# Two transformer blocks with conditioning on eight cores: where loads, gate rows, one head group's split, layer-1 modulation columns and the work behind the loop stand in the order

**Trace summary.** The page is one execution under the profiler, slowest core; times in us unless marked ns, Lnnn a source line. Parts: engine busy times, 40 slices in busy tenths (PEclk is TensorE's granted clock), DMA queues, the critical chain, the costliest instruction groups (busy, mean ns, idle before and its releaser), DMA issues.

```text
span 181.6 us, 3953 instructions; the slowest of 8 cores (176.9 to 181.6 us)
## 1 busy us (share of the span) xinstructions
PE 136.2 (75%) x1083; PEld 77.5 (43%) x1083; DVE 113.9 (63%) x307; ACT 81.6 (45%) x159; POOL 78.9 (43%) x201
## 2 busy tenths in 40 slices
PE   6638794876698988768999479839873059778994
PEld 2225562442333333423546355625442035443993
DVE  0075336687459999893834686355799998623552
ACT  3211342449858889672770014312577016561230
POOL 7150042887427766487760171010988930001200
PEclk9975999559879999996999978975999558999999
DMA  4864994511100111110000000700000000000000
GB/s 44 181 213 110 301 219 116 169 37 24 25 15 20 22 30 22 27 22 9 4 0 4 0 2 2 260 0 0 4 0 2 0 0 4 0 4 2 0 4 18
DMA packets 10813, 8.68 MB, mean 48 GB/s; under 512 B 5415, under 2 KB 9802, under 8 KB 10561
## 3 DMA queue, kind: packets, MB, share of 16 engines
q1 hardware_dynamic: 10647, 8.35, 17.5%
q10 hardware_dynamic: 144, 0.07, 0.9%
HBM read 7.29 MB, written 0.07 MB: 41 GB/s over the span
## 4 chain that ended last, share of the span: by engine, by line
PE 50%; DVE 18%; issue 13%; ACT 8%; DMA 5%; POOL 4%; DVEq 1%; ACTq 0%; POOLq 0%
PE ps L1114 7%; DVE qk L860 5%; DMA X<-in_x 5%; PE ps L1161 4%; PE ps L1096 4%; DVE nmx L785 4%; PE ps L990 3%; PE ps L1393 3%; ACT arena L546 3%; PE ps L999 3%; PE ps L1076 2%; PE ps L1362 2%; PE ps L1177 2%; PE ps L1287 2%; PE ps L1278 2%
## 5 line engine op out<-in xcount | busy, mean ns | idle before, releaser
L785 DVE TENSOR_REDUCE nmx<-ps 128x2 f32<-128x1024 f32 x32 | 38.3, 1219 | 9.3 <-PE ps L1076 9.0
L546 ACT ACTIVATE arena<-ps 128x512 f32<-128x512 f32 x64 | 34.8, 597 | 12.9 <-PE ps L1096 10.8
L319 POOL TENSOR_TENSOR rstd<-ve,minus_half 128x2 f32<-128x2 f32 (+1 forms) x7 | 4.9, 696 | 43.4 <-DVE ve L643 43.4
L1114 PE MATMUL ps<-arena,vS 128*32 128x256 f32 x256 | 19.4, 430 | 2.2 <-DVE o_tok L753 1.7
L962 PE MATMUL ps<-warm 128*128 128x512 bf16 x46 | 15.7, 490 | 1.6 <-DVE warm L720 1.6
L1076 PE MATMUL ps<-kqT 64*128 64x512 bf16 x64 | 14.0, 426 | 3.7 <-DVE nmx L785 3.1
L1096 PE MATMUL ps<-qmT,kqT 64*128 64x256 bf16 x128 | 13.7, 287 | 4.1 <-ACT arena L546 3.9
L490 ACT ACTIVATE hT<-ps,ab_b,ab_a 128x256 f32<-128x256 f32 (+1 forms) x6 | 3.3, 546 | 29.2 <-PE ps L970 13.9
L604 ACT ACTIVATE arena<-ps 128x1024 f32<-128x1024 f32 x8 | 8.1, 1024 | 13.5 <-PE ps L1287 13.5
L970 PE MATMUL ps<-cst,z 128*128 128x128 f32 x13 | 4.4, 360 | 11.8 <-DVE z L661 11.8
L389 POOL CAST qk<-nmx 128x2 bf16<-128x2 f32 x32 | 6.1, 192 | 15.4 <-DVE nmx L785 14.6
(11 more groups left out here) (188 smaller groups left out, 299.2 us busy)
## 6 DMA issues: line engine op xcount, KB each, us to landing
w<-in_w SPq DMA_DIRECT2D x1, 1296.0 KB, 19.2
w_m<-in_w SPq DMA_DIRECT2D x1, 1152.0 KB, 5.2
w_rest<-in_w_parts SPq DMA_DIRECT2D x1, 919.6 KB
w_m<-in_ada_cols SPq DMA_DIRECT2D x1, 870.0 KB, 8.7
qmT<-qk SPq DMA_TRANSPOSE x32, 2.2
wq_m<-in_wqkv SPq DMA_DIRECT2D x1, 432.0 KB, 9.6
arena<-in_ada_cols SPq DMA_DIRECT2D x1, 290.0 KB, 8.8
X<-in_x SPq DMA_DIRECT2D x2, 144.0 KB, 8.6
```

The costliest lines, as they stand in the source:

```text
L546: act.activation(prob0[:, g % NPROB, 2 * (n % 2) + hh, 2 * cp:2 * cp + 2, :].rearrange("p c q -> p (c q)"), ps[:, EX_BANK + v % NEX, :], A ...
L785: v.tensor_reduce(nmx[:, k, :], ps[:, b:b + 2, :], AX.X, ALU.max, negate=True).then_inc(a0["m_max"], 1)
L1114: last = mm(ps[RG * h:RG * (h + 1), PV_BANK, 0:SU], vS[:, hg, c, h, :], prob0[:, g % NPROB, h, c, :], start=(c == 0), stop=(c == T - 1), t ...
```

**Old kernel.**

| what | before |
|---|---|
| the profiled execution's own time | 183.11 us |
| span of the slowest core (all: 176.9 to 181.6) | 181.6 us |
| busy: TensorE (PE) / VectorE / ScalarE / GpSimd | 136.2 / 113.9 / 81.6 / 78.9 us |
| chain that ended last: PE / VectorE / issue / ScalarE / DMA / GpSimd | 50 / 18 / 13 / 8 / 5 / 4% |
| granted TensorE clock, 10 to 20 / 20 to 31 / 31 to 36 us | 0.66 / 1.00 / 0.54 |
| granted TensorE clock, 90 to 105 / 105 to 112 / 112 to 118 / 118 to 126 us | 1.00 / 0.76 / 1.00 / 0.63 |
| busy 36 to 60 us: PE / VectorE / ScalarE / GpSimd | 18.8 / 17.0 / 17.5 / 15.0 of 24 us |
| busy 60 to 90 us: PE / VectorE / ScalarE / GpSimd | 24.9 / 25.0 / 21.4 / 20.3 of 30 us |

**Computes.**

```python
def block0(x, c):                       # D = 144, 16 heads of 9
    mod = silu(c) @ ada_w + ada_b       # shift, scale, gate for attention and for the MLP
    sh_msa, sc_msa, g_msa, sh_mlp, sc_mlp, g_mlp = split(mod, 6)
    h = layer_norm(x) * (1 + sc_msa) + sh_msa
    x = x + g_msa * (softmax(q(h) @ k(h).T / 3) @ v(h) @ wo + wo_b)
    h = layer_norm(x) * (1 + sc_mlp) + sh_mlp
    return x + g_mlp * (gelu(h @ fc1_w + fc1_b) @ fc2_w + fc2_b)

def block1(x, c):                       # the same modulation with its own six columns
    x = x + g_msa * attention(modulate(norm(x)))
    xn = modulate(norm(x), sh_mlp, sc_mlp)
    top 2 of 4 experts by xn @ w_gate, softmax weights cw
    return x + g_mlp * sum_e cw[e] * (gelu(xn @ w1[e] + b1[e]) @ w2[e] + b2[e])
```

**Change tried.** Loads: x comes as one load with all four tiles of a partition side by side, behind the constants, which now carry the condition row; the q, k, v weights of the two layers are loaded apart, layer 1's late; other weights are laid out so that each partition's bytes are contiguous. Gate rows: from ahead of the loop into slots 1 to 4, into other banks. Head group 1: split by GpSimd in two token halves, the first as soon as the first half's q and k are there. Four warming matmuls ahead of the first projection are gone. All twelve layer-1 modulation columns stand in slots 14 to 25 (before: four in slots 20 to 23, eight behind the loop). Behind the loop the second half's last projection comes ahead of the first down products, and 21 warming matmuls are added in five places.

```diff
-KQ_SLOT = {2: 2, 3: 3, 6: 4, 7: 5, 9: 6, 10: 7}
+KQ_SLOT = {2: 2, 3: 3, 5: 4, 6: 5, 8: 6, 9: 7}
-COL_SLOT = 20
+COL_SLOT = 14
@@ sync
-            sp.dma_start(X[:, 0:TU, :], x[0:SU, :].rearrange("(c p) d -> p c d", p=P)).then_inc(s["x_in0"], 16)
-            sp.dma_start(X[:, TU:T, :], x[SU:S, :].rearrange("(c p) d -> p c d", p=P)).then_inc(s["x_in1"], 16)
             sp.dma_start(cst[:, :], consts).then_inc(s["consts_in"], 16)
+            sp.dma_start(X[:, :, :].rearrange("p t d -> p (t d)"), x).then_inc(s["x_in"], 16)
             sp.dma_start(ada_c0, ada_cols[:, 0:NMOD, :]).then_inc(s["ada0_in"], 16)
-            sp.dma_start(wq_m[:, :, :], wqkv.rearrange("l p f -> p l f")).then_inc(s["wq_in"], 16)
+            sp.dma_start(wq_m[:, 0, :], wqkv[:, 0, :]).then_inc(s["wq_in"], 16)
...
+            sp.dma_start(wq_m[:, 1, :], wqkv[:, 1, :]).then_inc(s["wq1_in"], 16)
@@ gpsimd
-            pool.wait_ge(s["qk_ev"], T)
-            pool.wait_ge(a0["spv"], U * NSPLIT)
-            g1, g2, g3 = [...]
-            split_begin(*g1)
-            split_middle(*g1)
-            max_parts(0)
-            split_end(*g1)
+            for u in range(U):
+                pool.wait_ge(s["qk_ev"], TU * (u + 1))
+                pool.wait_ge(a0["spv"], NSPLIT * (u + 1))
+                ts = norm_tiles(0, u)
+                split_group(pool, a0["spp"], NSPLIT * u, 1, ts, ts, sp_p)
+                pool.wait_ge(a0["spp"], NSPLIT * (u + 1))
+            g2, g3 = [...]
+            max_parts(0)
+            split_begin(*g2)
...
@@ scalar
-            act.dma_start(c_row[:, :], cond.partition_broadcast(P)).then_inc(s["cond_in"], 16)
             modulate(0, 0)
-            for t in range(TU):
-                qk_out(0, t)
             modulate(0, 1)
-            for t in range(TU, T):
+            for t in range(T):
                 qk_out(0, t)
             for t in range(T):
                 values_out(0, t)
-            (gate rows out, then)
-            for n in range(1, 4):
-                kq_out0(n)
+            kq_out0(1)
+            kq_out0(2)
+            kq_out0(3)
+            gates_out(0)
+            gates_out(1)
+            kq_out0(4)
@@ vector, in the loop
-                if COL_SLOT <= k < COL_SLOT + NMOD:
+                if COL_SLOT <= k < COL_SLOT + 3 * NMOD:
                     v.wait_ge(s["ada1_in"], 16)
                     column(NMOD + k - COL_SLOT)
@@ vector, behind the loop
-            columns(2)
-            modulation(2)
             heads_out(1, 3)
             outputs_copied(7)
             outputs0(7)
             last_heads_out(1, 4)
+            residual_proj(1)
+            stats(1, 1)
             residual_ffn(0)
             tile_sums(2, 0)
-            residual_proj(1)
-            stats(1, 1)
+            normalise(1, 1)
+            normalise_parts(1, 1)
...
@@ tensor, ahead of the loop
             transpose_main(0, 1)
-            keep_warm(3, 4)
...
             project_tails(0, 0)
+            project_values(0)
             project_main(0, 1)
             project_tails(0, 1)
             pe.wait_ge(s["cb_v"], 2)
-            project_values(0)
             project_values(1)
-            pe.wait_ge(s["qk_ev"], T)
-            pe.wait_ge(s["adag_in"], 32)
-            gate_rows(0)
-            gate_rows(1)
@@ tensor, in the loop
+                if k == 1:
+                    gate_main(0)
+                if k == 3:
+                    gate_tail(0)
+                if k == 4:
+                    gate_main(1)
+                    gate_tail(1)
@@ tensor, behind the loop
             project_first_heads0(1)
             outputs_to_tokens0(7)
+            pe.wait_ge(s["w_split"], 4 * FC1_PIECES)
+            up_tails(0)
+            transpose_last_heads0(1)
+            keep_warm(6, 2)
+            project_last_heads0(1)
             pe.wait_ge(s["gated"], GATED0)
             pe.wait_ge(s["ones_h"], 1)
             down(0)
-            transpose_last_heads0(1)
             down(1)
-            project_last_heads0(1)
+            keep_warm(6, 4)
             transpose_main(1, 1)
             transpose_parts(1, 1)
+            keep_warm(4, 2)
             up_main(1, range(NM0))
...
             down(2)
             down(3)
+            keep_warm(7, 10)
             transpose_main(2, 1)
+            keep_warm(7, 3)
             project_main(1, 1)
             project_tails(1, 1)
             keep_warm(1, 8)
```

More of the change, by code:

```diff
@@ L54 @@
 GATED = GATED0 + E // 2 + NM1 // 2
-CB_BANK, GATE_BANK = 5, (3, 2)
+CB_BANK, GATE_BANK = 5, (6, 4)
 Z_BANK = ((6, 7), (3, 3), (1, 3), (1,))
@@ L98, with two_blocks @@
 NHV = (1, 2)
-def two_blocks(nc, x, cond, consts, ada_cols, ada_gates, wqkv, w_tails, w_parts, wo, wo_tails, w1, w2, b2, out):
+def two_blocks(nc, x, consts, ada_cols, ada_gates, wqkv, w_tails, w_parts, wo, wo_tails, w1, w2_a, w2_last, w2_e, b2, out):
     ctx = ExitStack()
@@ L154, in two_blocks @@
         gates = sb("gates", [P, 4, D])
-        NC_ = (P, 8, 8, E, 4)
+        NC_ = (P, 8, 8, E, 4, D)
         cst = sb("cst", [P, sum(NC_)])
-        idf, ln_w, ln_b, gate_m, less = [cst[:, sum(NC_[:n]):sum(NC_[:n + 1])] for n in range(5)]
+        idf, ln_w, ln_b, gate_m, less, c_row = [cst[:, sum(NC_[:n]):sum(NC_[:n + 1])] for n in range(6)]
         ln_w = ln_w.rearrange("p (n k) -> p n k", n=4)
@@ L161, in two_blocks @@
         warm = sb("warm", [P, S], bf16)
-        c_row = sb("c_row", [P, D])
         silu_row = sb("silu_row", [P, D + 1])
@@ L190, in two_blocks @@
         psb = [ps[:, n, :].bitcast(bf16) for n in range(8)]
-        NAMES = """x_in0 x_in1 cond_in consts_in ada0_in ada1_in adag_in wq_in wt0_in wt1_in wf_in wt2_in w1_in w2_in
+        NAMES = """x_in consts_in ada0_in ada1_in adag_in wq_in wq1_in wt0_in wt1_in wf_in wt2_in w1_in w2_in
         wo_in we_in w2e_in out_done
@@ L283, in _ @@
             sp.dma_start(ada_gt[0:KT_, :], ada_gates[P:D + 1, :]).then_inc(s["adag_in"], 16)
[L284 to L288, removed]
+            sp.dma_start(wo_m[:, :, :], wo).then_inc(s["wo_in"], 16)
+            sp.dma_start(wo_t[:, :, :], wo_tails).then_inc(s["wo_in"], 16)
+            sp.dma_start(w2_0[:, 0:NM0 - 1, :], w2_a).then_inc(s["w2_in"], 16)
+            sp.dma_start(w2_0[0:R0 + 1, NM0 - 1, :], w2_last).then_inc(s["w2_in"], 16)
             sp.dma_start(w_rest[:, 0:W_GATE], w_parts[:, 0:W_GATE]).then_inc(s["wf_in"], 16)
@@ L292, in _ @@
             sp.dma_start(w_rest[:, W_GATE:], w_parts[:, W_GATE:]).then_inc(s["wt2_in"], 16)
-            sp.dma_start(w2_1[:, :, :], w2[HID + 1:, :].rearrange("(m p) d -> p m d", p=P)).then_inc(s["w2e_in"], 16)
+            sp.dma_start(wq_m[:, 1, :], wqkv[:, 1, :]).then_inc(s["wq1_in"], 16)
+            sp.dma_start(w_tail[0:RG, 3 * D:], w_tails[:, 3 * D:]).then_inc(s["wt1_in"], 16)
+            sp.dma_start(w2_1[:, :, :], w2_e).then_inc(s["w2e_in"], 16)
             sp.dma_start(b2_row[:, :, :].rearrange("p e d -> p (e d)"), b2.partition_broadcast(P)).then_inc(s["w2e_in"], 16)
@@ L346, in gate_products @@
             def gate_products(i):
+                if i:
+                    pool.wait_ge(s["gated"], i)
                 if i == 0:
@@ L411, in _ @@
             pool.wait_ge(s["ones_h"], 1)
-            pool.wait_ge(s["qk_ev"], T)
-            pool.wait_ge(a0["spv"], U * NSPLIT)
-            g1, g2, g3 = [(pool, a0["spp"], NSPLIT * (hg - 1), hg, range(T), range(T), sp_p) for hg in range(1, NHG)]
-            split_begin(*g1)
-            split_middle(*g1)
-            max_parts(0)
-            split_end(*g1)
[L421 to L441, removed]
             tail_rows(3 * D, NWT, 2)
@@ L448, in _ @@
                 pool.memset(below[:, e, 0:e], 1.0).then_inc(s["below_p"], 1)
+            for u in range(U):
[4 more added lines that the diff above has]
+                pool.wait_ge(a0["spp"], NSPLIT * (u + 1))
+            g2, g3 = [(pool, a0["spp"], NSPLIT * hg, hg, range(T), range(T), sp_p) for hg in range(2, NHG)]
+            max_parts(0)
+            split_begin(*g2)
+            max_parts(1)
+            split_middle(*g2)
+            max_parts(2)
+            split_end(*g2)
+            pool.wait_ge(a0["spp"], 3 * NSPLIT)
+            max_parts(3)
+            split_begin(*g3)
+            max_parts(4)
+            split_middle(*g3)
+            max_parts(5)
+            split_end(*g3)
+            pool.wait_ge(a0["spp"], 4 * NSPLIT)
+            max_parts(6)
+            for k in range(7, NSLOT):
+                max_parts(k)
+                weights(k - 7)
+            at = NSLOT - 7
             rstd_of(1, 0)
@@ L461, in _ @@
             pool.wait_ge(s["zero_q"], zq)
-            for i in range(at, at + 10):
+            for i in range(at, at + 12):
                 weights(i)
@@ L465, in _ @@
             rstd_of(2, 0)
-            for i in range(at + 10, at + 15):
+            for i in range(at + 12, at + 19):
                 weights(i)
@@ L472, in _ @@
                 pool.wait_ge(a1["spp"], NSPLIT * (hg - NHV[1] + 1))
```

(81 more changed lines are left out.)

**Estimate beforehand.** The prediction saw TensorE and GpSimd alternating on one path ahead of the loop, and TensorE and VectorE limiting the loop. Gains of 5.5 + 1 + 2.5 + 2 = 11 us took 183.0 to 172.0 us, range 167.5 to 177.5.

**Effect.** Change in run time: -7.3%.

| | before | after |
|---|---|---|
| median | 182.83 us | 169.44 us (168.93 to 173.6) |
| ratio | | 0.927, interval 0.922 to 0.932 |
| profiled execution / span of its slowest core | 183.11 / 181.6 us | 169.58 / 167.9 us (cores 164.2 to 167.9) |
| mean granted TensorE clock of that core | 0.878 | 0.939 |

The account below looks back on a forecast made before the run.

Parts of the forecast that it names:

- The first step: Ahead of the loop: without warming and with modulate(0, 1) earlier, first scores 4 us earlier, first exponential near 34, 8 us earlier.
- x only as a risk: Ahead of the loop, in the strongest opposing case: x lands later behind larger constants, helping lead to 182 us.
- the row at 42.22: Ahead of the loop: profile row the prediction read as the start of the first exponential in the kernel before, 42.22 us.
- the loop takes back 2.5 us; 5.5 remain at its end: In the loop: gate rows, their copies and eight more columns cost 2.5 us of the head start; 5.5 us remain.
- about 1 us for the columns behind the loop: Behind the loop: VectorE time of four columns ahead of the head copies goes, about 1 us gained.
- The step of 2.5 us for down products in TensorE's idle time: Behind the loop: down products fill TensorE's 3.39 us idle time for the second half's norm, worth 2.5 us.
- The step of warming, 2.5 less 0.5 us: Behind the loop: warming in idle time speeds up products, projections and what follows by 2.5 us, less 0.5 for warming in the way.

**Why the prediction was right, and where its steps were wrong.**

The forecast was 172.0 us, range 167.5 to 177.5; measured were 169.44. The time and the direction came out, but of the 11 us summed up for it, 5 did not come, and the largest part of the 13.4 us was in no term. On the slowest core the gain divides like this: 0.4 us up to the loop's last four maxima (forecast 5.5), 5.0 us from there until the last q and k of layer 1 are copied out, at 126.27 us before and 120.81 after (forecast 5.5 for columns, down products and warming together), and 8.2 us from there to the residual of layer 1's attention (forecast nothing).

**The main cause, which the prediction missed: a VectorE stall beside GpSimd.** In the kernel before, eleven gate products ran on GpSimd without a gap, and one tiny VectorE instruction on the critical path took 8.48 us until they were over. The change makes each product wait for the one before, which leaves GpSimd idle for about 0.14 us between two of them. With these two lines alone the kernel before went from 182.3 to 175.5 us; without them the changed kernel went from 169.44 to 177.45 us. So the wait brings 6.8 to 8.0 of the 13.4 us. It was in no term of the prediction, and neither its diff nor its rows had it; yet the row was there to be found, a two-element operation with a mean of 1227 ns on the page of the profile and 5% of the chain. That the two engines contend for something is shown by these runs; what for, is not. The Trainium skill, page "SBUF — State Buffer", section "Who interferes with whom", names a port pair that VectorE and GpSimd share, held as an exclusive lock for a whole instruction, so that the later one blocks fully. The trace agrees that the later one blocks (small operations of 0.16 us took up to 0.77 us beside single products of 0.79 us), but where the products had no gap it stayed blocked for eleven of them, not for one; the measurement decides.

**The first step, loop start 4 us earlier and first exponential 8 us earlier, near 34 us: wrong at both ends.** The first maximum came 8.2 us earlier. Of this the loads bring about half: x in one load of long rows landed at 5.3 instead of 9.4 us, and the new loads put into the kernel before (with the wait) brought its first maximum 4.0 us forward; the prediction had x only as a risk. But the first exponential came at 37.25 us. Two things failed: the row at 42.22 was taken for the first exponential of the kernel before, which was at 39.94 (the chain names only what lies on it), so that the gain was 2.7 us; and between the maxima and the exponentials stands a DMA transpose of the queries, which no term held. The first of them was issued at 23.05 us, and the one that the chain waited for landed at 36.1, behind loads of 6.1 MB on the same queue, of which 5.05 MB had moved by 23.05 us. With the last 1.6 MB of them moved behind the loop the transposes landed after 2.2 us (median) and the time fell to 164.97 us. In the kernel before the same loads held the transposes too, at their issue:

```profile
17.36 16.41 SPq L294 DMA_DIRECT2D b_row<-in_b  x1
```

SyncE was held for 16.41 us at the issue of the last load, until 33.77, and issued the first transpose at 33.89, though GpSimd had the first queries ready at 31.20. So in both kernels the loads decided when the first queries' transposes could land, and an earlier first maximum could bring the first exponential forward only a little. The Trainium skill, page "DMA: Bandwidth & Descriptors", section "Queues, rings and completion order", says that each DMA engine takes descriptors in ring order; the trace agrees, with 11.31 us for a transfer that otherwise takes 2.2 us.

**The step "the loop takes back 2.5 us; 5.5 remain at its end": wrong.** 0.4 us remained. The twelve columns in the loop were priced by VectorE's busy time and a sum of 2.5 us with the gate rows. The size was about right (the eight columns alone cost 2.1 to 2.9 us from the 13th maximum on; the gate rows were not measured apart), but it came off a head start of 2.7 us and not 8. With eight of them back behind the loop the kernel took 166.04 us, 3.4 less, some 2 us of it in the loop and the rest in how fast the first projection of layer 1 ran.

**The step "about 1 us for the columns behind the loop": wrong.** With the eight columns back behind the loop, the stretch from the last maxima to the end was no longer: 92.6 us on the slowest core of either kernel, and 90.9 against 92.6 us as the median of eight cores.

**The step of 2.5 us for down products in TensorE's idle time: borne out by the traces, but not tested alone.** From the last maxima to the second half's residual, which no longer waits for the down products, the kernel gained 4.1 us (26.2 to 22.1), and the 3.39 us of idle time ahead of the transposes are gone. Of this, 1.4 us are lost again by the third tile's MLP (ahead by 4.5, then by 3.1), where the tails at the lower clock stand.

**The step of warming, 2.5 less 0.5 us: right in size, wrong for the most part in its cause.** Up products and last projections got 2.7 us shorter (4.18 to 2.54, 2.26 to 1.21), as the granted clock rose from 0.61 and 0.50 to 1.00. Yet without the 21 warming matmuls the up products stayed at 2.54 us, so what holds the clock there is something else in the new order, most likely the down products in the former idle time. The warming by itself was worth 1.1 us by the medians (170.53 against 169.44), which the intervals do not resolve.

Two errors of opposite sign met: some 5 us too many at the loop's end, and a stall of 8 us that was not seen. That the sum fell within the range is in large part luck; without the two lines of the wait the same change took 177.45 us, at the range's upper end.

**What to carry to other kernels.**

Look on the page for instructions whose mean does not fit their size, and look at the single ones: here a two-element operation with a mean over 1 us was held up by another engine, and a wait between GpSimd's instructions was worth 6.8 us or more, the largest single part of the gain. Before a head start is counted, follow it to the next thing that every later stage needs, DMA transfers in the same queue among them; move loads that are needed late behind the small transfers that are needed now. Fill idle time where the critical path doesn't pass: the same eight column products cost over 2 us inside the loop, and behind it no cost showed.

**What the runs showed of the hardware.**

A VectorE instruction that meets a run of GpSimd instructions on SBUF without gaps can stay blocked for the whole run: 8.48 us and 8.09 us against eleven products of 0.79 us. It hit an instruction with two SBUF inputs (kernel before) and one with a single input (change without the wait); reductions from PSUM beside the products of the change took 0.68 or 0.69 us, as elsewhere. Idle time of about 0.14 us between the products ended it: 1.00 us at most in the kernel before with the wait, and 0.78 us in the change.

x (288 KB) as one load with the rows of a partition joined landed 3.8 us after its issue; as two loads of 144 KB the first took 8.4 us. The order and layout of the other early loads changed too, so the share of the long rows is not shown.
